# Attention and expert layer on 8 cores: queries projected earlier in a quad, a cast moved to ScalarE, means kept as sums

## The chip, the cores and the metric

The kernel runs on the 8 cores of one Trainium2 chip, one launch, with no exchange between the cores. The time is the device time in microseconds (us) of the slowest core. Engines are called as the profile calls them: PE is TensorE (PEld its weight loads), DVE VectorE, ACT ScalarE, POOL GpSimd, SP SyncE, which here only issues transfers.

## What is computed

```python
# x: (2, 1024, 128); 16 heads of 64, one key/value head shared by all, causal, with one null key
q = (ln(x) @ Wq).reshape(b, n, 16, 64).transpose(0, 2, 1, 3) * 64 ** -0.5
kv = concatenate([null_kv, ln(x) @ Wkv])          # keys and values are the same
sim = where(causal_mask, -inf, q @ kv.T)
out = (softmax(sim) @ kv) .reshape(b, n, 1024) @ Wout
x = x + ln(out)
# feed-forward: 8 experts, the best 2 weighed by their softmax scores, and one shared expert
h = ln(x); comb = top-2 of softmax(h @ gate_w.T)
y = sum_e comb[:, e] * (silu(h @ w1[e]) * (h @ w3[e]) @ w2[e]) + shared(h)
x = x + ln(y)                                      # ln: (x - mean) / sqrt(var + 1e-5)
```

## The kernel before

Each core takes 256 of the tokens of one batch (every fourth) and all 1024 keys of it. Precision is kept by splitting values into a high part in a reduced fp32 format and a low part, the rest: `q_split` holds the high queries in rows 0 to 63 and the low ones in rows 64 to 127.

The 16 heads go through attention in four **quads** of four heads, quad 0 to quad 3. A quad consists of steps: 6 in quad 0, 5 each in quads 1 and 2, 6 in quad 3. They are numbered through (`s`: quad 0 is 0 to 5, quad 1 is 6 to 10, quad 2 is 11 to 15). For each step PE makes scores into `scores` (`score(s)`: lines L816, L820, L823), ACT takes the exponential into `probs` or `psums` (L638, L645), and PE multiplies these with the values into `o_ps` (`weigh(s)`, L872). POOL adds the probabilities up for the denominators (`add_up`, L413).

Between these steps PE does the preparation of the *next* quad, by a table (`FILL`, and `FIRST_FILL` for quad 0), whose entries stand under the position of the step in its quad:

- "max": one of 14 units (0 to 13) that finds the largest score of each query: a matmul into a bank of `misc` (L772, a mask by L775), and a reduction by DVE (L1165). After the last, DVE joins them into `m_all` (L1173).
- "mt": PE turns `m_all` (L783) and DVE spreads it over rows of `q_hi` (`spread_rows`, L1187). The low matmuls of `score` of the next quad need these rows.
- "q": the projection of the queries of the quad after the next (`queries`, 6 matmuls, L754), which ACT copies out as high parts (`high_queries`, two at L548) and DVE finishes as low parts (`low_queries`, two at L1156).
- "den": denominators (L789), from which DVE makes factors and scales the heads (`normalize`, L1195 to L1211).

"max", "mt", "q" and "den" take turns on the three banks of `misc` in the order of the table. PE waits (`take`) until the use three places earlier has been read: for a "max" by its reduction, for a "q" by `low_queries`. In the step at hand the first two entries stand between `score(s + 1)` and `weigh(s)`, the others behind `weigh(s)`; in a quad's last step all stand ahead of `score(s + 1)`.

Every engine runs its instructions in the order written. DVE works through the table in its order; ahead of quad 1's entries it makes the means of `wout_sb` and of `x_sb` (`find_mean`: a sum, L1225, and a scaling, L1226, each). In quad 1, ahead of `normalize`, it casts the selection matrix into `sel` (L1308); that matrix lies in `heads_out`, which `normalize` writes. After quad 2 it subtracts the means (`without_mean`, L1229).

## Time and profile before

| what | us |
|---|---|
| median of 2 runs (145.12 and 146.13) | 145.62 |
| the profiled execution, time | 146.26 |
| span of its slowest core, core 0 | 144.5 |
| spans of cores 1 to 7 | 144.0, 137.9, 142.0, 143.5, 140.1, 143.2, 140.8 |
| mean granted TensorE clock of cores 0 to 7, of full speed | 0.928, 0.928, 0.962, 0.951, 0.939, 0.958, 0.939, 0.958 |
| PE busy, core 0 | 126.8 (88% of the span) |
| DVE, ACT, POOL busy, core 0 | 96.2, 79.6, 78.2 |

The span runs from the first to the last instruction of a core. The granted clock is 1.00 at 2.4 GHz and 0.50 at 1.2 GHz. In the timelines below, times are us from the span's start, a name such as `misc` stands for all of its buffers, and the number in square brackets is the idle time of the engine ahead of the row, with the instruction that ended it; "x2" says that a row joins two instructions, and a matmul's time overlaps that of the next. A row of windows gives a stretch, its length, the busy time and count of PE, PEld, DVE, ACT and POOL, then the granted clock, the share of the DMA engines and GB/s. Most measurements of this kernel lie within 0.7 us of each other.

### The profile page before, as it was taken

What the parts mean: (1) busy time and instruction counts of PE and PEld (TensorE: products, weight loads), DVE (VectorE), ACT (ScalarE), POOL (GpSimd) and SP (SyncE); (2) the same over time, 40 slices, a digit from 0 to 9 for tenths busy, and PEclk for the clock granted to TensorE, in tenths of its full rate; (3) what the DMA queues carried; (4) which work ended last, traced back from release to release, by engine and by line L of the source; (5) the groups of instructions that cost most, each with busy time, mean ns of one, the idle gap of its engine ahead of it and who ended that gap; (6) DMA issues with size and microseconds to landing.
All of it is one profiled execution on the core that took longest, in us unless ns stands there. A gap on an engine that the chain in (4) does not pass through costs nothing.

```text
span 144.5 us, 2359 instructions; the slowest of 8 cores (137.9 to 144.5 us)
## 1 busy us (share of the span) xinstructions
PE 126.8 (88%) x815; PEld 88.0 (61%) x815; DVE 96.2 (67%) x221; ACT 79.6 (55%) x169; POOL 78.2 (54%) x80
## 2 busy tenths in 40 slices
PE   7409999989999499895899899999979999999980
PEld 2106656656665356463276456676849888999960
DVE  6358456685779825799326788377475746799942
ACT  4046776775447051438304935516277778796672
POOL 6020650595998537880077690925950099565900
PEclk9955999999999758999559999999999999999999
DMA  3799993053030300000000000000000000000001
GB/s 74 140 299 273 293 299 95 2 124 93 0 107 7 107 0 0 0 0 0 5 0 2 0 0 0 0 5 0 0 2 5 0 0 0 5 2 0 0 0 36
DMA packets 6429, 7.13 MB, mean 49 GB/s; under 512 B 362, under 2 KB 5546, under 8 KB 6418
## 3 DMA queue, kind: packets, MB, share of 16 engines
q1 hardware_dynamic: 6418, 6.99, 17.9%
q8 instruction: 6, 0.10, 0.3%
q14 instruction: 5, 0.04, 0.1%
HBM read 6.86 MB, written 0.13 MB: 48 GB/s over the span
## 4 chain that ended last, share of the span: by engine, by line
PE 59%; DVE 15%; POOL 7%; issue 6%; DMA 5%; ACT 5%; SPq 1%; POOLq 1%; DVEq 0%
PE misc L772 10%; PE o_ps L872 9%; POOL probs L516 7%; PE scores L816 6%; PE scores L1077 6%; PE scores L820 5%; DMA wide_sb<-wide_f 5%; DVE q_split L1156 3%; PE misc L872 2%; DVE sel L1308 2%; DVE m_part L1165 2%; PE misc L775 2%; PE scores L929 2%; PE misc L1110 1%; DVE x_mean L1226 1%
## 5 line engine op out<-in xcount | busy, mean ns | idle before, releaser
L413 POOL TENSOR_TENSOR psums<-psums,probs 128x512 f32<-128x512 f32 (+6 forms) x27 | 29.9, 1106 | 23.1 <-issue 11.6
L1165 DVE TENSOR_REDUCE m_part<-misc 128x1 f32<-128x258 f32 (+5 forms) x56 | 25.7, 497 | 19.3 <-PE misc L775 14.0
L645 ACT ACTIVATE probs<-scores 128x512 f32<-128x512 f32 (+3 forms) x20 | 15.3, 768 | 27.4 <-PE scores L823 21.5
L772 PE MATMUL misc<-keys_both,q_split 128*128 128x384 f32 (+10 forms) x56 | 20.6, 427 | 5.1 <-DVE q_split L1156 2.9
L516 POOL TENSOR_TENSOR probs<-probs,comb_wide 128x256 f32<-128x256 f32 x22 | 17.8, 835 | 13.0 <-ACT comb_wide L715 8.7
L772 PEld LDWEIGHTS misc<-keys_both,q_split 128*128 128x128 f32 (+1 forms) x56 | 11.7, 221 | 11.5 <-issue 3.6
L816 PE MATMUL scores<-q_split,keys_both 128*128 128x512 f32 (+3 forms) x48 | 18.2, 409 | 0.0
L820 PE MATMUL scores<-q_hi,keys_both 128*128 128x512 f32 (+3 forms) x48 | 16.9, 379 | 0.0
L1378 DVE TENSOR_TENSOR q_split<-probs,q_hi 128x256 fp32r<-128x256 f32 (+1 forms) x24 | 14.1, 608 | 3.0 <-ACT q_hi L703 3.0
L461 POOL TENSOR_TENSOR wu_lo<-wu_raw,wu_hi 128x752 fp32r<-128x752 f32 x8 | 14.3, 1792 | 3.0 <-ACT wu_hi L559 3.0
L872 PE MATMUL o_ps<-probs,v_sb 128*64 128x256 f32 (+6 forms) x108 | 13.9, 373 | 0.0
L872 PEld LDWEIGHTS o_ps<-probs,v_sb 128*64 128x64 f32 x108 | 7.1, 142 | 6.8 <-issue 5.2
L1372 DVE TENSOR_TENSOR probs<-xk_sb,scores 128x256 f32<-128x256 f32 (+1 forms) x23 | 9.2, 410 | 2.2 <-ACT xk_sb L692 2.2
L816 PEld LDWEIGHTS scores<-q_split,keys_both 128*128 128x128 f32 x48 | 9.7, 211 | 1.2 <-issue 0.4
L703 ACT ACTIVATE q_hi<-probs 128x256 fp32r<-128x256 f32 (+1 forms) x24 | 9.4, 412 | 1.6 <-POOL probs L516 1.6
L820 PEld LDWEIGHTS scores<-q_hi,keys_both 128*128 128x128 f32 x48 | 9.9, 209 | 0.5 <-issue 0.2
L1077 PE MATMUL scores<-xo_hi,wu_hi 128*128 128x256 f32 (+1 forms) x46 | 9.8, 295 | 0.0
L692 ACT ACTIVATE xk_sb<-scores 128x256 f32<-128x256 f32 (+1 forms) x23 | 8.5, 377 | 1.7 <-PE scores L1077 1.3
L1077 PE MATMUL scores<-xo_lo,wu_hi 128*128 128x256 f32 (+1 forms) x46 | 9.2, 282 | 0.0
L1077 PE MATMUL scores<-xo_hi,wu_lo 128*128 128x256 f32 (+1 forms) x46 | 9.2, 280 | 0.0
L638 ACT ACTIVATE psums<-scores 128x512 f32<-128x512 f32 (+1 forms) x6 | 4.4, 740 | 7.0 <-PE scores L823 3.7
L537 ACT ACT_TABLE_LOAD x6 | 7.7, 1283 | 0.8 <-PEq L1465 0.7
(193 smaller groups left out, 267.2 us busy)
## 6 DMA issues: line engine op xcount, KB each, us to landing
wu_raw<-w_up SPq DMA_DIRECT2D x8, 376.0 KB, 6.2
wout_sb<-wout SPq DMA_DIRECT2D x1, 512.0 KB, 9.5
psums<-wq SPq DMA_DIRECT2D x1, 384.0 KB, 7.2
heads_out<-select SPq DMA_DIRECT2D x1, 280.0 KB
xk_sb<-x_keys SPq DMA_DIRECT2D x2, 128.0 KB, 3.2
xk_sb<-x_keys SPq DMA_DIRECT2D x1, 256.0 KB, 6.2
wide_sb<-wide_f SPq DMA_DIRECT2D x1, 136.5 KB, 6.7
psums<-wq SPq DMA_DIRECT2D x1, 128.0 KB, 7.0
```

What stands on the lines that cost most here:

```text
L413: eng.tensor_tensor(acc, acc, probs[:, step_no[s] % NPB, off:off + w], ALU.add).then_inc(summed, 1)
L461: pool.tensor_tensor(wu_lo[:, :, chunk(c)], wu_raw[:, c % NRAW, :, :], wu_hi[:, :, chunk(c)].bitcast(F32), ALU.subtract).then_inc(up_low, 1)
L516: pool.tensor_tensor(hidden[0:rows, i % NH, :], hidden[0:rows, i % NH, :], comb_wide[0:rows, gate, :], ALU.mult).then_inc(scaled, 1)
L645: done = act.activation(probs[:, step_no[s] % NPB, 0:total(parts) - first], step_cols(s)[:, first:total(parts)], ACT.Exp)
L703: act.activation(hidden_hi[0:rows, i % NHS, :], hidden[0:rows, i % NH, :], ACT.Copy).then_inc(hidden_high, 1)
L772: mm = pe.matmul(bank[:, 0:n], q_split[rows, q % QB, g * P:(g + 1) * P], k_hi[rows, c0:c0 + n], start=True, stop=True)
L816: pe.matmul(dst, k_hi[:, kb * P:(kb + 1) * P], q_split[:, q % QB, cols], start=first, stop=False, skip_group_check=True)
L820: mm = pe.matmul(dst, k_lo[:, kb * P:(kb + 1) * P], q_hi[:, par, cols], start=False, stop=True, skip_group_check=True)
L872: mm = pe.matmul(bank[odd * DH:(odd + 1) * DH, dst], v_sb[:, kb, :], parity_of(src, odd), start=kb == 0 and (t0 == 0 or q == QUADS - 1), s ...
L1077: mm = pe.matmul(up_bank(i)[0:rows, m, :], weights[:, m, c0:c0 + rows], tokens[:], start=m == 0 and weights is wu_hi and tokens is xo_hi, ...
L1165: dve.tensor_reduce(m_part[:, g, slot:slot + 1], misc[:, use_no["max", q, i] % MB, 0:n], AX_X, ALU.max).then_inc(unit_max, 1)
L1378: dve.tensor_tensor(hidden_lo[0:rows, i % NHS, :], hidden[0:rows, i % NH, :], hidden_hi[0:rows, i % NHS, :].bitcast(F32), ALU.subtract).th ...
```

## The change

Three things are changed.

1. In quad 0 the "q" entry goes from the last step to the fourth (position 3), behind its five "max" entries. In quad 1 it goes from the last step to the second (position 1). Quad 2 has no such entry. ACT copies the high parts one step later than the projection, at that step's place behind the exponentials. DVE does the low parts two entries later than the table has them (`LOW_LATER`).
2. The cast into `sel` goes from DVE to ACT, behind the exponentials of step 5 (`SEL_AT`).
3. DVE no longer scales the sums. The subtraction multiplies them by -1/128 itself and adds the source. ACT makes `x_mean` from `x_sum`, which POOL needs at the end, behind the table load ahead of the projections' squares.

```diff
--- before.py
+++ after.py
@@ -162,10 +162,10 @@
 
 
     MB = 3
-    FIRST_FILL = {1: ["max"] * 3, 2: ["max"] * 5, 3: ["max"] * 5, 4: ["max"] * 1, 5: ["mt", "q"]}
+    FIRST_FILL = {1: ["max"] * 3, 2: ["max"] * 5, 3: ["max"] * 5 + ["q"], 4: ["max"] * 1, 5: ["mt"]}
 
     WARM = (12, 3, 1, 8, 3, 1)
-    FILL = {0: ["max"] * 4, 1: ["max"] * 5, 2: ["max"] * 5, 3: ["mt", "den", "q"], 4: []}
+    FILL = {0: ["max"] * 4, 1: ["max"] * 5 + ["q"], 2: ["max"] * 5, 3: ["mt", "den"], 4: []}
 
     def fill_of(q):
         if q == QUADS - 1:
@@ -251,9 +251,9 @@
 
         gate_hi, gate_lo = sb("gate_hi", [P, E], F32R), sb("gate_lo", [P, E], F32R)
 
-        x_mean, x_rest = sb("x_mean", [P, TB, 1]), sb("x_rest", [P, TB, D])
+        x_sum, x_mean, x_rest = sb("x_sum", [P, TB, 1]), sb("x_mean", [P, TB, 1]), sb("x_rest", [P, TB, D])
         x1_rest, x1 = sb("x1_rest", [P, TB, D]), sb("x1", [P, TB, D])
-        w_mean, take_mean = sb("w_mean", [P, PAIRS, 1]), sb("take_mean", [P, P])
+        w_sum, take_mean = sb("w_sum", [P, PAIRS, 1]), sb("take_mean", [P, P])
         squares, square_sum = sb("squares", [P, D]), sb("square_sum", [P, 3 * TB])
         logits, rest, comb = sb("logits", [P, TB, E]), sb("rest", [P, TB, E]), sb("comb", [P, TB, E])
         top, low = sb("top", [P, TB, 8]), sb("low", [P, TB])
@@ -301,6 +301,7 @@
         rstd_ready, shift_ready, norm_act = sem("rstd_ready"), sem("shift_ready"), sem("norm_act")
         wout_centered, squared = sem("wout_centered"), sem("squared")
         x1_ready, x1_done = sem("x1_ready"), sem("x1_done")
+        x_summed, mean_ready = sem("x_summed"), sem("mean_ready")
         eps_ready, tables_set = sem("eps_ready"), sem("tables_set")
         turned, t_high, t_low = sem("turned"), sem("t_high"), sem("t_low")
         consts_ready, weights_high, weights_low = sem("consts_ready"), sem("weights_high"), sem("weights_low")
@@ -378,7 +379,7 @@
         COPY_AT = 2
         UP_BANKS, WIDEN_AT = 4, 6
         FIRST_AT = (8, 9, 12)
-        LAG = 10
+        LAG, SEL_AT, LOW_LATER = 10, 5, 2
 
 
         SPLIT_LAG, SPLIT_END, CLOSING = 7, 3, 6
@@ -505,6 +506,7 @@
 
 
             pool.wait_ge(x1_ready, TB)
+            pool.wait_ge(mean_ready, 1)
             pool.tensor_tensor(x1[:], x1_rest[:], x_mean[:].broadcast_to([P, TB, D]), ALU.add).then_inc(x1_done, 1)
 
 
@@ -653,11 +655,12 @@
                 if pos == 0 and q:
                     act.wait_ge(av_done, s)
                     take_heads(q - 1, o_ps[:], o_sb[:, (q - 1) % 2, :])
-                ahead = pos == start[q + 1] - start[q] - 1
-                due = fill_of(q).get(pos, [])[:None if ahead else 2] + fill_of(q).get(pos - 1, [])[2:]
-                for kind, of, _ in due:
+                for kind, of, _ in fill_of(q).get(pos - 1, []):
                     if kind == "q":
                         high_queries(of)
+                if s == SEL_AT:
+                    act.wait_ge(sel_loaded, 16)
+                    act.activation(sel[:].rearrange("e g n -> e (g n)"), sel_raw, ACT.Copy).then_inc(sel_ready, 1)
                 if pos == COPY_AT and q < QUADS - 1:
                     copy_queries(q + 1)
                 for c in HIGH_AT.get(s, ()):
@@ -668,6 +671,8 @@
                     high_queries(1)
 
             load_table(2, ACT.Sqrt)
+            act.wait_ge(x_summed, 1)
+            act.activation(x_mean[:], x_sum[:], ACT.Copy, scale=1.0 / D).then_inc(mean_ready, 1)
 
             for t in range(TB):
                 act.wait_ge(proj_filled, t + 1)
@@ -1220,13 +1225,9 @@
                 normalize(QUADS - 1 + t, DEN_LAST, half, slice(PAIRS - 2, PAIRS), slice(t * P, (t + 1) * P),
                           O_BANKS[t][:, half], False)
 
-            def find_mean(mean, src):
-
-                link(dve.tensor_reduce(mean, src, AX_X, ALU.add))
-                link(dve.tensor_scalar(mean, mean, 1.0 / D, None, ALU.mult))
-
-            def without_mean(dst, src, mean, rows):
-                return dve.tensor_tensor(dst, src, mean.broadcast_to([P, rows, D]), ALU.subtract)
+            def without_mean(dst, src, total, rows):
+                return dve.scalar_tensor_tensor(out=dst, in0=total.broadcast_to([P, rows, D]), scalar=-1.0 / D, in1=src,
+                                                op0=ALU.mult, op1=ALU.add)
 
 
             link(dve.memset(k_lo[DH:P, :].bitcast(F32), 0.0))
@@ -1287,26 +1288,27 @@
                 if q == 1:
 
                     dve.wait_ge(wout_loaded, 16)
-                    find_mean(w_mean[:], wout_sb[:])
+                    link(dve.tensor_reduce(w_sum[:], wout_sb[:], AX_X, ALU.add))
                     dve.wait_ge(own_loaded, 16)
-                    find_mean(x_mean[:], x_sb[:])
-                for pos in range(start[q + 1] - start[q]):
-                    for kind, of, i in fill_of(q).get(pos, []):
-                        if kind == "q":
-                            low_queries(of)
-                        elif kind == "max":
-                            maxima(of, i)
-                            if i == U - 1:
-                                whole_maxima(of)
-                        elif kind == "mt":
-                            for half in range(2):
-                                spread_rows(of, half)
-                        elif kind == "den":
-                            if of == 0:
-
-                                dve.wait_ge(sel_loaded, 16)
-                                dve.tensor_copy(sel[:].rearrange("e g n -> e (g n)"), sel_raw).then_inc(sel_ready, 1)
-                            normalize_quad(of)
+                    dve.tensor_reduce(x_sum[:], x_sb[:], AX_X, ALU.add).then_inc(x_summed, 1)
+                    dve.wait_ge(x_summed, 1)
+                work = [use for pos, made in sorted(fill_of(q).items()) for use in made]
+                for use in [use for use in work if use[0] == "q"]:
+
+                    at = work.index(use)
+                    work.insert(at + LOW_LATER, work.pop(at))
+                for kind, of, i in work:
+                    if kind == "q":
+                        low_queries(of)
+                    elif kind == "max":
+                        maxima(of, i)
+                        if i == U - 1:
+                            whole_maxima(of)
+                    elif kind == "mt":
+                        for half in range(2):
+                            spread_rows(of, half)
+                    elif kind == "den":
+                        normalize_quad(of)
 
             def reciprocals(n, done, end):
                 dve.wait_ge(sqrt_done, done)
@@ -1325,8 +1327,8 @@
                                   ).then_inc(norm_done, 1)
 
 
-            without_mean(wout_sb[:], wout_sb[:], w_mean[:], PAIRS).then_inc(wout_centered, 1)
-            link(without_mean(x_rest[:], x_sb[:], x_mean[:], TB))
+            without_mean(wout_sb[:], wout_sb[:], w_sum[:], PAIRS).then_inc(wout_centered, 1)
+            link(without_mean(x_rest[:], x_sb[:], x_sum[:], TB))
             link(dve.tensor_scalar(take_mean[:], ident, -1.0 / D, None, ALU.add))
 
             normalize_quad(QUADS - 2)
```

The order of instructions on **PE at the turn from quad 0 to quad 1**: unit 13 of the maxima, `weigh(4)`, "mt", then "q", and the scores of quad 1 (L816, L820). Before:

```order
L772 MATMUL misc<-keys_both,q_split 128x258
L775 MATMUL misc<-wideb_sb 128x130
L872 MATMUL o_ps<-probs,v_sb 64x256 x2
L872 MATMUL o_ps<-probs,v_sb 64x128 x2
L783 MATMUL misc<-wide_sb,m_all 8x128
L754 MATMUL misc<-early 128x256 x6
L816 MATMUL scores<-q_split,keys_both 128x512 x2
L820 MATMUL scores<-q_hi,keys_both 128x512
```

After:

```order
L777 MATMUL misc<-keys_both,q_split 128x258
L780 MATMUL misc<-wideb_sb 128x130
L877 MATMUL o_ps<-probs,v_sb 64x256 x2
L877 MATMUL o_ps<-probs,v_sb 64x128 x2
L788 MATMUL misc<-wide_sb,m_all 8x128
L821 MATMUL scores<-q_split,keys_both 128x512 x2
L825 MATMUL scores<-q_hi,keys_both 128x512
```

The six matmuls of `queries(2)` no longer stand between the turned maxima and the scores that need them spread; they stand ahead of `score(5)`, behind unit 12.

**PE in quad 1, second step**: units 6 to 8, and the scores of the fourth step. Before:

```order
L772 MATMUL misc<-keys_both,q_split 128x258
L775 MATMUL misc<-wideb_sb 128x130
L772 MATMUL misc<-keys_both,q_split 128x384
L772 MATMUL misc<-keys_both,q_split 128x386
L775 MATMUL misc<-wideb_sb 128x130
L816 MATMUL scores<-q_split,keys_both 128x512
L820 MATMUL scores<-q_hi,keys_both 128x512
```

After:

```order
L777 MATMUL misc<-keys_both,q_split 128x258
L780 MATMUL misc<-wideb_sb 128x130
L777 MATMUL misc<-keys_both,q_split 128x384
L777 MATMUL misc<-keys_both,q_split 128x386
L780 MATMUL misc<-wideb_sb 128x130
L759 MATMUL misc<-early 128x256 x6
L821 MATMUL scores<-q_split,keys_both 128x512
L825 MATMUL scores<-q_hi,keys_both 128x512
```

`queries(3)` now stands behind unit 8. Of the three banks, the third use behind it is unit 11, behind `weigh(8)`, and that one waits for `low_queries(3)`.

**DVE in quad 1**: from the sums to the scaled heads. Before:

```order
L1225 TENSOR_REDUCE w_mean<-wout_sb 128x8
L1226 TENSOR_SCALAR w_mean<-w_mean 128x8
L1225 TENSOR_REDUCE x_mean<-x_sb 128x2
L1226 TENSOR_SCALAR x_mean<-x_mean 128x2
L1165 TENSOR_REDUCE m_part<-misc 128x1 x14
L1173 TENSOR_REDUCE m_all<-m_part 128x8
L1187 TENSOR_TENSOR q_hi<-misc,wide_sb 8x512 x2
L1308 CAST sel<-heads_out 40x1792
L1195 STREAM_TRANSPOSE den_t<-misc 128x512
L1197 RECIPROCAL inv_16<-den_t 128x16
L1200 STREAM_TRANSPOSE inv<-inv_16 128x512
L1211 TENSOR_TENSOR heads_out<-o_sb,inv 128x512
L1156 TENSOR_TENSOR q_split<-misc,q_split 64x2x8x32 x2
```

After:

```order
L1291 TENSOR_REDUCE w_sum<-wout_sb 128x8
L1293 TENSOR_REDUCE x_sum<-x_sb 128x2
L1170 TENSOR_REDUCE m_part<-misc 128x1 x11
L1161 TENSOR_TENSOR q_split<-misc,q_split 64x2x8x32 x2
L1170 TENSOR_REDUCE m_part<-misc 128x1 x3
L1178 TENSOR_REDUCE m_all<-m_part 128x8
L1192 TENSOR_TENSOR q_hi<-misc,wide_sb 8x512 x2
L1200 STREAM_TRANSPOSE den_t<-misc 128x512
L1202 RECIPROCAL inv_16<-den_t 128x16
L1205 STREAM_TRANSPOSE inv<-inv_16 128x512
L1216 TENSOR_TENSOR heads_out<-o_sb,inv 128x512
```

Two scalings, the cast and the low queries at the end are gone; the low queries stand behind eleven of the fourteen reductions.

## Rows read from the trace of the kernel before

**Rows 1.** Timeline of PE, core 0: start, us, operation, [idle before, releaser].

```profile
48.95 0.58 PE L772 MATMUL misc<-keys_both,q_split 128*128 128x256 f32 x1 [2.18 <-DVE m_part L1165]
...
60.65 0.38 PE L783 MATMUL misc<-wide_sb,m_all 128*8 128x128 f32 x2 [0.55 <-DVE m_all L1173]
...
69.33 0.48 PE L772 MATMUL misc<-keys_both,q_split 128*128 128x130 f32 x1 [2.27 <-DVE q_split L1156]
...
82.97 0.39 PE L783 MATMUL misc<-wide_sb,m_all 128*8 128x128 f32 x2 [0.55 <-DVE m_all L1173]
```

**Rows 2.** The page, core 0, 40 equal slices of 3.6 us: granted clock in tenths, GB/s.

```profile
PEclk9955999999999758999559999999999999999999
...
GB/s 74 140 299 273 293 299 95 2 124 93 0 107 7 107 0 0 0 0 0 5 0 2 0 0 0 0 5 0 0 2 5 0 0 0 5 2 0 0 0 36
```

**Rows 3.** Windows, core 7, the stretch with the second wait.

```profile
66.00:78.00 12.00, 9.72 (x63) 5.97 (x62) 7.82 (x16) 6.94 (x8) 6.31 (x5) 1.00 0.01 2
```

**Rows 4.** Timeline of DVE, core 0, turns of quads 0 and 1.

```profile
40.76 1.29 DVE L1187 TENSOR_TENSOR q_hi<-misc,wide_sb 8x512 fp32r<-8x512 f32 x2 [0.48 <-PE misc L783]
42.30 1.41 DVE L1156 TENSOR_TENSOR q_split<-misc,q_split 64x512 fp32r<-64x512 f32 x2 [0.25 <-ACT q_split L548]
43.74 1.22 DVE L1225 TENSOR_REDUCE w_mean<-wout_sb 128x8 f32<-128x1024 f32 x1
45.00 1.01 DVE L1226 TENSOR_SCALAR w_mean<-w_mean 128x8 f32<-128x8 f32 x1
46.04 0.42 DVE L1225 TENSOR_REDUCE x_mean<-x_sb 128x2 f32<-128x256 f32 x1
46.49 2.07 DVE L1226 TENSOR_SCALAR x_mean<-x_mean 128x2 f32<-128x2 f32 x1
...
62.39 2.93 DVE L1308 CAST sel<-heads_out 40x1792 fp32r<-40x1792 f32 x1
```

**Rows 5.** Timeline of POOL, core 0.

```profile
46.47 2.60 POOL L413 TENSOR_TENSOR psums<-psums,probs 128x896 f32<-128x896 f32 x2 [0.49 <-ACT probs L645]
...
62.58 1.79 POOL L461 TENSOR_TENSOR wu_lo<-wu_raw,wu_hi 128x752 fp32r<-128x752 f32 x1
```

**Rows 6.** Timeline of DVE, core 2.

```profile
60.68 1.08 DVE L1308 CAST sel<-heads_out 40x1792 fp32r<-40x1792 f32 x1
...
73.15 1.16 DVE L1165 TENSOR_REDUCE m_part<-misc 128x1 f32<-128x512 f32 x2 [0.70 <-PE misc L772]
```

**Rows 7.** Timeline of PE, core 2, quad 2.

```profile
65.77 0.33 PE L772 MATMUL misc<-keys_both,q_split 128*128 128x130 f32 x1 [0.43 <-DVE q_split L1156]
...
67.69 0.36 PE L772 MATMUL misc<-keys_both,q_split 128*128 128x256 f32 x1
...
74.30 0.74 PE L772 MATMUL misc<-keys_both,q_split 128*128 128x384 f32 x3
...
76.40 0.39 PE L783 MATMUL misc<-wide_sb,m_all 128*8 128x128 f32 x2 [0.54 <-DVE m_all L1173]
```

**Rows 8.** Timeline of PE, core 3, quad 2.

```profile
68.25 0.33 PE L772 MATMUL misc<-keys_both,q_split 128*128 128x130 f32 x1 [2.30 <-DVE q_split L1156]
...
80.46 0.39 PE L783 MATMUL misc<-wide_sb,m_all 128*8 128x128 f32 x2 [0.54 <-DVE m_all L1173]
```

**Rows 9.** Timeline of PE, core 0, turn of quad 0 to 1.

```profile
40.65 0.99 PE L754 MATMUL misc<-early 128*128 128x256 f32 x6
...
42.21 0.48 PE L820 MATMUL scores<-q_hi,keys_both 128*128 128x512 f32 x1
```

**Rows 10.** Timeline of ACT, core 0.

```profile
52.57 1.04 ACT L554 ACTIVATE q_hi<-q_split 64x1024 fp32r<-64x1024 f32 x1
...
103.86 0.28 ACT L528 ACTIVATE squares<-misc 128x128 f32<-128x128 f32 x1 [2.61 <-PE misc L920]
```

**Rows 11.** Timeline of DVE, core 0, quad 3.

```profile
94.00 2.10 DVE L413 TENSOR_TENSOR psums<-psums,probs 128x512 f32<-128x512 f32 x2 [2.23 <-ACT probs L645]
```

**Rows 12.** Timeline of PE, core 7.

```profile
49.63 0.39 PE L772 MATMUL misc<-keys_both,q_split 128*128 128x256 f32 x1 [2.18 <-DVE m_part L1165]
```

## The prediction

> **What bounds the kernel now.** I read the chain of work that ended last, then PE's timeline for its idle gaps, then the granted clock, core by core. PE is busy for 126.8 of 144.5 us on the slowest core and carries 59% of the chain, so what counts is where PE stands still and where it runs slow. Between 40 and 84 us it stands still for long at two places only. At 46.77 it waits 2.18 us ahead of unit 3 of quad 2's maxima, for DVE to read unit 0 out of its bank. At 67.06 it waits 2.27 us ahead of unit 0 of quad 3's maxima, for DVE's low queries [rows 1]. Behind the first wait the clock falls, on core 0 to digits of 7, 5 and 8 from 47 to 58 us, and behind the second to 5 and 5 from 69 to 76 [rows 2]. The first fall is on all eight cores. The second is on five of them (0, 1, 3, 4 and 6); on core 7, for one, the clock stays at 1.00 [rows 3]. So a wait costs its own length and, afterwards, a slow stretch.
>
> The size of the slow stretch comes from pairs of cores. From unit 0 to the turned maxima, quad 2 takes 82.97 - 69.33 = 13.64 us on core 0 [rows 1], 80.46 - 68.25 = 12.21 on core 3 [rows 8] and 76.40 - 65.77 = 10.63 on core 2 [rows 7], which stays at full clock. A fall costs 3.0 or 1.6 us. Quad 1 gives the same: 60.65 - 48.95 = 11.70 on core 0 [rows 1], while its pattern from unit 3 on takes 76.40 - 67.69 = 8.71 at full clock [rows 7], again 3.0.
>
> What makes DVE late is in its own row. At the first place, behind the low queries, it sums `wout_sb` (1.22) and `x_sb` (0.42) and scales 8 and 2 numbers in 1.01 and 2.07 us. The 2.07 is no work: it ends inside POOL's additions that started at 46.47 [rows 4, 5]. At the second it casts `sel` in 2.93 us on core 0, beside a POOL subtraction from 62.58 to 64.37, but in 1.08 on core 2, where PE's wait is only 0.43 [rows 4 to 7].
>
> **The change, step by step, on core 0.**
>
> *The scalings leave DVE.* Minus 1.01 + 2.07 = 3.08 us there [rows 4].
>
> *The projection in quad 0 moves up.* It is the same 0.9 us of PE work (six matmuls, 0.99 with overlap [rows 9]), so it costs nothing in sum, but it was a cover. Before, it ran while DVE spread the rows (1.29 us from 40.76 [rows 4]); the scores behind it started almost unhindered, the second low one at 42.21, 1.88 after the turned maxima at 40.33 (the projection's row starts at 40.65 [rows 9]). Now the turned maxima come 0.9 later, and PE must wait out the spread: the rows are complete 0.43 + 1.29 = 1.72 after them, and the second low matmul follows at 1.77, where 0.95 would do without the wait. The projection's own bank is that of unit 10, just being reduced: a wait between 0 and 0.58 (a large reduction, half of 1.16 [rows 6]), I take 0.3. Together PE is 0.9 + 0.3 - 0.1 = 1.1 us later at this turn. The bounds are 0.7 and 1.5.
>
> *Is unit 3 still late?* PE would come to it at 46.77 + 1.1 = 47.9. DVE ends the spread at 43.3, does the low queries (1.41, the high parts are long ready) until 44.7, the two sums until 46.4, and unit 0 until 46.8. So the wait is gone with 1.1 us to spare. Gain at unit 3: 48.95 - 47.9 = 1.05 us, and with no wait no fall of the clock: 8.7 instead of 11.7 us to the turned maxima.
>
> *The projection in quad 1 moves up.* Again 0.9 us of PE in another place, with a small wait for its bank (0.2). But it takes one of three banks, and the third use behind it, unit 11, needs `low_queries(3)`. On DVE these stand behind units 9 and 10. At full clock (core 2's quad 2 is the pattern) DVE ends units 9 and 10 at 73.15 + 1.16 = 74.31, just when PE is ready for unit 11, at 74.30 [rows 6, 7]. Now 1.41 of low queries come between: 74.31 + 1.41 + 0.08 = 75.80. **This is a new wait of 1.5 us.** ACT doesn't add to it: its two copies take 1.2 and are done by then, and `copy_queries` behind them (1.04 [rows 10]) only delays an exponential that PE needs a `weigh` later. In bounds: 1.2 to 1.9. Queued behind the waiting unit 11 on PE are units 12 and 13, the scores and the turned maxima; behind the low queries on DVE, their reductions. All of them move with it.
>
> *Turn from quad 1 to 2.* The cast and the low queries leave DVE (2.93 + 1.41), the projection leaves PE (0.9). The spread ends before the scores need it, since the denominators and a `weigh` stand between. From the turned maxima to unit 0 it was 69.33 - 60.65 = 8.68, less the wait of 2.27, less 0.9: 5.5 us.
>
> *The cast on ACT.* 1792 columns, from 1.04 for 1024 [rows 10]: about 1.7 us, at most 2. It stands ahead of the exponentials of step 6, whose scores are ready only about 1.1 us later than before, at the place where ACT used to copy queries for 1.2. The selection matrix is issued ahead of the second chunk of `wu_raw`, among the first transfers, and these are through at 25 us, where the slice from 25.3 to 28.9 shows 2 GB/s [rows 2], long before 42. Cost nothing; without this cover, up to 0.5.
>
> *The rest.* ACT's `x_mean` needs 0.2 to 0.3 us where ACT is idle for 2.61 before the squares [rows 10]. The fused subtractions pass over the same 1024 and 256 columns as the sums, which take 1.22 and 0.42 [rows 4]; if the fused form took twice as long, 1.6 more in all, DVE still has 2.23 idle behind them [rows 11]. Nothing, except that they can't gain either.
>
> **The sum.** The turned maxima of quad 2 come at 47.9 + 8.7 (rest of quad 1) + 0.9 + 0.2 (projection) + 1.5 (new wait) + 5.5 (turn) + 10.6 (quad 2 at full clock) = 75.3, against 82.97: 7.6 us earlier with rounding. Behind it nothing changes, and the clock's digits stay at 9 to the end [rows 2]: core 0's span becomes 136.9. The slowest core is then one that starts late; core 7 reaches unit 3 at 49.63, 0.68 behind core 0 [rows 12, 1]: 137.6. Around the span lie 146.26 - 144.5 = 1.76 us, which makes 139.4; the profiled execution was 0.64 above the median of the runs shown, so 138.7 on their scale.
>
> That holds if the clock stays up. The new wait of 1.5 lies between 0.55, behind which it never fell [rows 1], and 2.18, behind which it fell everywhere. With eight cores and the slowest counting, one late core that falls is enough. I take one fall at the smaller price, 1.6: **140.3 us**.
>
> A page's rule says otherwise. The Trainium skill, "TensorE: Matmul & The Clock Gate", Part 1: The HAM clock gate, has the slower level come back only after a time in which PE did nothing at all, a longer one than a short gap. The trace doesn't agree: 2.18 us of idleness were enough on all cores here. By that rule the new wait would leave the clock alone, which is the rival that follows.
>
> **The rivals.**
>
> *The clock stays up on every core*: 138.7. For it: it stayed up on cores 5 and 7 behind a wait of 2.27, a longer one. Against: on four or five other cores it didn't. 0.25. The forecast itself, one fall of 1.6 on a late core: 0.45.
>
> *The new wait costs the long fall, or a second fall comes behind the exposed spread at the turn of quad 0*: 138.7 + 3.0 = 141.7, or up to 143.3 with 1.6 more. 0.17.
>
> *The change does not free DVE in time*: the sums stay ahead of unit 0, and if the spread or the low queries are over 1.1 us later than worked out, unit 3 waits again, about 1 us, with a fall: 140.3 + 1 + 1.6 = 142.9, to 145 with the long one. For it: the 1.1 is the difference of long sums. 0.09.
>
> *Slower: the clock falls oftener.* There are more waits now, though shorter: the spread at the turn of quad 0, the projection's bank, the 1.5 in quad 1, and 0.55 ahead of each turned maxima. My gain of 7.6 is 6.0 of clock. Each long fall takes 3.0 back; two give 144.7, and from the third on the kernel is slower: 138.7 + 9.0 = 147.7. Against: none fell behind 0.55. 0.04.
>
> **How the numbers follow.** The likeliest time is 140.3. The range must leave out at most 0.2: from 138.2 (the clock up, the small waits at their lower bounds) to 142.9, where the rival of DVE in time begins. About 2%, 2.9 us, is what a measurement of this kernel can tell from no change. Faster by more, under 142.7: the forecast, the first rival and nearly all of the second, 0.85. Within 2%: 0.11. Slower by over 2%: 0.04.
>
> **What would show it.** In the changed kernel's profile: no wait of DVE's at unit 3 and none at unit 0 of quad 3; a wait of about 1.5 us ahead of unit 11 in quad 1 for `low_queries`; the second low score matmul of quad 1 about 1 us later than 42.21; ACT's cast at 1.7 us and no exponential late by it; a granted clock below 1.00 behind the new wait on some cores only. I would be wrong if the wait at unit 11 is much shorter or PE waits for ACT there, if unit 3 still waits, or if the clock falls in places with waits under 1 us.

## The result, and the profile after

| | us, median (range) | runs |
|---|---|---|
| before | 145.65 (144.17 to 146.55) | 10 |
| changed | 140.04 (139.05 to 140.4) | 11 |

The ratio is 0.961, with a 95% interval from 0.9564 to 0.9655: the changed kernel takes 5.6 us less. The forecast of 140.3 is 0.3 us off, and most of its steps can be found in the timelines at about their forecast times. The experiments then show that the gains were booked to the wrong parts of the change: the sums alone, or the cast alone, bring more than all three edits together, and the moves alone bring as much.

Three of the executions in the tables of this document (one each of the kernel before, h_both and ab_both) took 8 to 12% longer, with a lower granted clock on one die; they count in the medians and ranges, and the ratios leave them out.

The profiled execution took 140.01 us. Its slowest core is core 3, and the times below are core 0's unless another is named; core 0 began its first maxima 0.52 us earlier than before (30.40 against 30.92), so 0.5 is to be added where a time is set against rows 1 to 10.

PE, core 0, timeline: start, us, operation, and idle time with what ended it. It answers to [rows 1, 9]:

```profile
38.05 0.99 PE L759 MATMUL misc<-early 128*128 128x256 f32 x6 [0.25 <-DVE m_part L1170]
...
41.03 0.39 PE L788 MATMUL misc<-wide_sb,m_all 128*8 128x128 f32 x2
...
42.29 0.48 PE L825 MATMUL scores<-q_hi,keys_both 128*128 128x512 f32 x1 [0.21 <-DVE q_hi L1192]
...
42.81 0.49 PE L825 MATMUL scores<-q_hi,keys_both 128*128 128x512 f32 x1
...
47.19 0.36 PE L777 MATMUL misc<-keys_both,q_split 128*128 128x256 f32 x1
...
56.30 0.73 PE L777 MATMUL misc<-keys_both,q_split 128*128 128x384 f32 x3 [1.43 <-DVE q_split L1161]
...
58.40 0.39 PE L788 MATMUL misc<-wide_sb,m_all 128*8 128x128 f32 x2 [0.55 <-DVE m_all L1178]
...
65.56 0.31 PE L777 MATMUL misc<-keys_both,q_split 128*128 128x130 f32 x1
...
76.16 0.39 PE L788 MATMUL misc<-wide_sb,m_all 128*8 128x128 f32 x2 [0.54 <-DVE m_all L1178]
```

The reader is to see what is missing: no bracket at 47.19 (unit 3, 2.18 before) and none at 65.56 (unit 0 of the next quad, 2.27 before). In their place stands one wait, 1.43 ahead of unit 11 at 56.30. It is on all eight cores, at 1.42 to 1.44.

DVE, core 0, which answers to [rows 4]:

```profile
42.78 1.41 DVE L1161 TENSOR_TENSOR q_split<-misc,q_split 64x512 fp32r<-64x512 f32 x2
44.22 1.22 DVE L1291 TENSOR_REDUCE w_sum<-wout_sb 128x8 f32<-128x1024 f32 x1
45.48 0.42 DVE L1293 TENSOR_REDUCE x_sum<-x_sb 128x2 f32<-128x256 f32 x1
45.93 0.62 DVE L1170 TENSOR_REDUCE m_part<-misc 128x1 f32<-128x130 f32 x2
...
53.64 1.16 DVE L1170 TENSOR_REDUCE m_part<-misc 128x1 f32<-128x512 f32 x2 [1.68 <-PE misc L777]
54.83 1.41 DVE L1161 TENSOR_TENSOR q_split<-misc,q_split 64x512 fp32r<-64x512 f32 x2
```

The low queries at 54.83 end at 56.24, and unit 11 starts 0.06 later: that is the new wait. Ahead of 53.64 DVE was idle for 1.68 us; the 1.41 of low queries would have fitted there, had they stood before the two reductions.

The cast of the selection, now on ACT, is the row that answers to DVE's 2.93 and 1.08 [rows 4, 6]:

```profile
41.60 1.68 ACT L663 ACTIVATE sel<-heads_out 40x1792 fp32r<-40x1792 f32 x1
```

The granted clock, on the page, core 3, 40 slices of 3.5 us, against [rows 2]:

```profile
PEclk9965899999999999959999999999999999999999
```

Behind the start of the kernel (the 6, 5 and 8 of the first five slices) one digit of 5 is left. It stands behind the wait at unit 11. Five cores (0, 2, 3, 5, 6) have this fall, cores 1, 4 and 7 don't. What it costs is read from core 7, which kept its clock:

```profile
57.67 0.73 PE L777 MATMUL misc<-keys_both,q_split 128*128 128x384 f32 x3 [1.43 <-DVE q_split L1161]
59.77 0.39 PE L788 MATMUL misc<-wide_sb,m_all 128*8 128x128 f32 x2 [0.55 <-DVE m_all L1178]
...
75.89 0.39 PE L788 MATMUL misc<-wide_sb,m_all 128*8 128x128 f32 x2 [0.55 <-DVE m_all L1178]
```

From unit 11 to the second turned maxima core 7 takes 75.89 - 57.67 = 18.22 us, core 0 takes 76.16 - 56.30 = 19.86: the fall costs 1.6 us.

### The profile page after: what moved, and what is told of

The parts are those of the page before. It is cut to its first block, busy times and chain, and to the rows that moved or that the text cites. A ratio compares the mean times of both kernels' runs of the same rounds, so it can differ in the third digit from the quotient of the medians.

```text
span 138.2 us, 2359 instructions; the slowest of 8 cores (135.1 to 138.2 us)
## 1 busy us (share of the span) xinstructions
PE 122.7 (89%) x815; PEld 84.9 (61%) x815; DVE 90.1 (65%) x218; ACT 81.3 (59%) x171; POOL 78.1 (57%) x80
## 4 chain that ended last, share of the span: by engine, by line
PE 65%; DVE 8%; POOL 8%; issue 6%; DMA 5%; ACT 4%; SPq 1%; POOLq 1%; DVEq 0%
PE o_ps L877 10%; PE misc L777 9%; POOL probs L518 8%; PE scores L821 7%; PE scores L825 6%; PE scores L1082 6%; DMA wide_sb<-wide_f 5%; DVE m_part L1170 3%; PE misc L794 3%; PE misc L877 2%; PE misc L759 2%; PE misc L780 2%; PE scores L934 2%; DVE q_split L1161 2%; PE scores L828 2%
## 5 line engine op out<-in xcount | busy, mean ns | idle before, releaser
L777 PE MATMUL misc<-keys_both,q_split 128*128 128x384 f32 (+10 forms) x56 | 18.1, 385 | 2.1 <-DVE q_split L1161 2.1
L821 PE MATMUL scores<-q_split,keys_both 128*128 128x512 f32 (+3 forms) x48 | 17.2, 389 | 0.0
L825 PE MATMUL scores<-q_hi,keys_both 128*128 128x512 f32 (+3 forms) x48 | 16.0, 360 | 0.2 <-DVE q_hi L1192 0.2
L777 PEld LDWEIGHTS misc<-keys_both,q_split 128*128 128x128 f32 (+1 forms) x56 | 10.1, 193 | 7.4 <-issue 3.0
L825 PEld LDWEIGHTS scores<-q_hi,keys_both 128*128 128x128 f32 x48 | 9.1, 191 | 1.2 <-issue 0.9
L821 PEld LDWEIGHTS scores<-q_split,keys_both 128*128 128x128 f32 x48 | 8.8, 193 | 1.7 <-issue 0.9
```

What stands on the lines that cost most here:

```text
L777: mm = pe.matmul(bank[:, 0:n], q_split[rows, q % QB, g * P:(g + 1) * P], k_hi[rows, c0:c0 + n], start=True, stop=True)
L821: pe.matmul(dst, k_hi[:, kb * P:(kb + 1) * P], q_split[:, q % QB, cols], start=first, stop=False, skip_group_check=True)
L825: mm = pe.matmul(dst, k_lo[:, kb * P:(kb + 1) * P], q_hi[:, par, cols], start=False, stop=True, skip_group_check=True)
```

## The experiments

Kernels with the same time of before ran in one group, on one chip, and share those runs.

| kernel | us, median | before | ratio (95%) |
|---|---|---|---|
| a_sums | 136.76 | 145.38 | 0.9421 (0.938 to 0.9462) |
| b_cast | 137.54 | 145.38 | 0.9457 (0.9386 to 0.9527) |
| c_moves | 139.29 | 145.38 | 0.9607 (0.9546 to 0.9668) |
| d_low_now | 137.01 | 145.38 | 0.9435 (0.9372 to 0.9498) |
| e_warm | 138.51 | 145.36 | 0.9529 (0.9495 to 0.9564) |
| f_before_warm | 140.31 | 145.36 | 0.9658 (0.9624 to 0.9693) |
| g_q0_back | 137.64 | 145.36 | 0.9461 (0.9393 to 0.9528) |
| h_both | 136.09 | 145.36 | 0.9355 (0.9314 to 0.9396) |
| k_order | 136.88 | 145.4 | 0.9428 (0.9376 to 0.948) |
| w_only | 137.01 | 145.4 | 0.9429 (0.9371 to 0.9488) |
| x_only | 137.07 | 145.4 | 0.9442 (0.9388 to 0.9497) |
| ab_both | 137.05 | 145.4 | 0.9438 (0.938 to 0.9495) |

### The three parts, one at a time

**a_sums**: the kernel before with only the sums. The subtraction and ACT's `x_mean` are as in the change; the cut shows only DVE's lines.

```diff
-                    find_mean(w_mean[:], wout_sb[:])
+                    link(dve.tensor_reduce(w_sum[:], wout_sb[:], AX_X, ALU.add))
-                    find_mean(x_mean[:], x_sb[:])
+                    dve.tensor_reduce(x_sum[:], x_sb[:], AX_X, ALU.add).then_inc(x_summed, 1)
```

> The kernel before with only the means changed (sums kept, scaled in the subtraction, x_mean on ScalarE). Theory of the late DVE: 3.1 us leave DVE ahead of unit 0, so the wait of 2.18 at unit 3 of quad 2's maxima is gone and with it the first fall of the clock; the second wait (2.3) and its fall stay. 145.65 - 2.2 - 1.6 to 3.0: about 141.3 (140.5 to 142.2). Rival, that the moved projections are what pays: over 144.5.

**b_cast**: the kernel before with only the cast on ACT.

```diff
+                if s == SEL_AT:
+                    act.activation(sel[:]..., sel_raw, ACT.Copy).then_inc(sel_ready, 1)
-                                dve.tensor_copy(sel[:]..., sel_raw).then_inc(sel_ready, 1)
```

> The kernel before with only the cast of the selection on ScalarE. Theory of the late DVE: the wait at unit 3 stays at 2.18 with its fall; ahead of unit 0 of quad 3, DVE is 2.9 earlier on cores where the cast ran beside POOL, and the wait of 2.3 and its fall are gone. 145.65 - 2.3 - 1.6 to 3.0: about 141.4 (140.5 to 143). Rival, the cast now holds the exponentials of step 6 on ScalarE and PE waits there instead: 143.5 to 145.

**c_moves**: the kernel before with only the projections and what hangs on them (ACT's high parts, DVE's low parts) moved; the cut shows the two tables.

```diff
-    FIRST_FILL = {..., 3: ["max"] * 5, 4: ["max"] * 1, 5: ["mt", "q"]}
+    FIRST_FILL = {..., 3: ["max"] * 5 + ["q"], 4: ["max"] * 1, 5: ["mt"]}
-    FILL = {..., 1: ["max"] * 5, 2: ["max"] * 5, 3: ["mt", "den", "q"], 4: []}
+    FILL = {..., 1: ["max"] * 5 + ["q"], 2: ["max"] * 5, 3: ["mt", "den"], 4: []}
```

> The kernel before with only the projections moved (and the low halves two entries later). Theory: the turn of quad 0 loses its cover (+0.9), the wait at unit 3 stays near 2.0, a wait at unit 11 of quad 1 comes (0.5 to 1.4), the wait at unit 0 of quad 3 goes (-2.3) with its fall: about 143.3 (142 to 145). Rival, that the moves carry the gain of the whole change: 141 or less.

They gave 136.76, 137.54 and 139.29 us. All three expectations missed, all to the same side, by 4.5, 3.9 and 4.0 us. Each part alone removes the wait at unit 3, though two of them leave the scalings where they were. Their rows say why. First POOL of the kernel before, core 0, in a window that ends at 48.5, so that the first of the two additions in [rows 5] stands alone:

```profile
46.47 2.07 POOL L413 TENSOR_TENSOR psums<-psums,probs 128x896 f32<-128x896 f32 x1 [0.49 <-ACT probs L645]
```

It ends at 48.54, the scaling that came up at 46.49 ends at 48.56 [rows 4]. The scaling of two numbers came up 0.02 us behind the addition and stood until its end. On all eight cores the addition is first, by 0.02 to 0.06 us. Now b_cast, core 0, its DVE, POOL and PE in turn:

```profile
44.54 1.03 DVE L1229 TENSOR_SCALAR w_mean<-w_mean 128x8 f32<-128x8 f32 x1
45.61 0.42 DVE L1228 TENSOR_REDUCE x_mean<-x_sb 128x2 f32<-128x256 f32 x1
46.06 0.17 DVE L1229 TENSOR_SCALAR x_mean<-x_mean 128x2 f32<-128x2 f32 x1
```

```profile
43.77 1.77 POOL L461 TENSOR_TENSOR wu_lo<-wu_raw,wu_hi 128x752 fp32r<-128x752 f32 x1
46.92 2.65 POOL L413 TENSOR_TENSOR psums<-psums,probs 128x896 f32<-128x896 f32 x2 [1.38 <-ACT probs L645]
```

```profile
45.70 1.08 PE L875 MATMUL o_ps<-psums,v_sb 128*64 128x512 f32 x4 [0.83 <-ACT o_sb L576]
```

The same 2-element scaling takes 0.17 us. ACT's cast made its exponential and so POOL's addition 0.9 us later, and the scaling slipped through ahead of it. (The 8-element one still ends with POOL's subtraction, at 45.54 and 45.57.) The cast itself costs PE 0.83 at the copy of the heads, where the prediction had allowed up to 0.5 without its cover. In c_moves the turn of quad 0 is later, with the same effect:

```profile
45.48 0.42 DVE L1223 TENSOR_REDUCE x_mean<-x_sb 128x2 f32<-128x256 f32 x1
45.93 0.17 DVE L1224 TENSOR_SCALAR x_mean<-x_mean 128x2 f32<-128x2 f32 x1
...
59.93 2.73 DVE L1310 CAST sel<-heads_out 40x1792 fp32r<-40x1792 f32 x1
```

Its cast is held too (2.73), but with the low queries gone from behind it nobody waits. The wait at unit 11 is in c_moves as in the changed kernel, 1.43 on every core, and the clock fell behind it on two cores.

In a_sums, the second wait shrank as well, from 2.27 to 0.96, with the cast still on DVE. In the kernel before, the cast had come up just behind another POOL operation, one of 32 columns with a subtraction queued behind it. POOL, core 0 and core 2 (the casts are in [rows 4, 6], at 62.39 and 60.68):

```profile
62.35 0.26 POOL L488 TENSOR_TENSOR psums<-psums,probs_edge 8x32 f32<-8x32 f32 x1
...
60.70 1.20 POOL L488 TENSOR_TENSOR psums<-psums,probs_edge 8x32 f32<-8x32 f32 x1
```

On core 0 the cast is 0.04 us behind, stands for both POOL operations and takes 2.93; on core 2 it is 0.02 us ahead, takes 1.08, and POOL's operation is the one that stands. The other six cores are as core 0, 0.02 to 0.05 us behind and 2.92 to 2.96 long. Now a_sums, its DVE, POOL and PE, core 0:

```profile
57.07 1.60 DVE L1309 CAST sel<-heads_out 40x1792 fp32r<-40x1792 f32 x1
```

```profile
56.46 1.27 POOL L414 TENSOR_TENSOR psums<-psums,probs 128x512 f32<-128x512 f32 x1 [0.17 <-POOL psums L414]
57.81 1.00 POOL L489 TENSOR_TENSOR psums<-psums,probs_edge 8x32 f32<-8x32 f32 x1
```

```profile
62.68 0.33 PE L776 MATMUL misc<-keys_both,q_split 128*128 128x130 f32 x1 [0.96 <-DVE q_split L1160]
```

With quad 1 at full clock the cast comes up earlier in POOL's row of work, beside the addition that ends at 57.73. It stands for the rest of that one, goes ahead of the 32-column operation and takes 1.60 instead of 2.93; now POOL's operation is the one held (1.00, and 0.26 in the kernel before). 2.93 - 1.60 = 1.33 on DVE, 2.27 - 0.96 = 1.31 on PE. Behind 0.96 no core's clock fell. So in the kernel before, the first collision made the first wait, the first fall, over half of the second wait and the second fall, and a_sums ends the row of dominoes at its first piece. That the first fall, and not the first wait, shifts the cast into the second collision is shown by f_before_warm below.

### Is it the instant, or the work?

The sharpest test leaves out nothing. **k_order** is the kernel before with the same four DVE instructions in another order:

```diff
-  reduce w_mean; scale w_mean; reduce x_mean; scale x_mean
+  reduce w_mean; reduce x_mean; scale w_mean; scale x_mean
```

> The kernel before with every instruction kept and only the order of four DVE instructions changed: both reductions of the means first, then both scalings. Theory 1 (an instant decides: a scaling that comes up while POOL is at an addition stands until POOL is free, and before, the 2-element one came up 0.02 us into POOL's 2.6 us addition of 896 columns): the first scaling now comes up at 45.46 on core 0's scale and waits for POOL's operation that ends at 45.97 (some 0.7 us in its row), the second comes up near 46.2, ahead of the addition at 46.47, and takes 0.17; unit 3 of quad 1 doesn't wait, the clock stays at 1.00 there, and the kernel goes like the one with the sums: 136.8 us (136.3 to 137.8), 8 to 9 us below the kernel before, with nothing taken out. Theory 2 (the prediction's: the price is that of the work on DVE's line): as much work in the same place, 145 us.

**w_only** and **x_only** take out one scaling each; x_only the 2.07, w_only the 1.01. The subtraction of what stays a sum is the fused one, and in x_only ACT makes `x_mean`; the cut shows only DVE's sums.

```diff
-                    find_mean(w_mean[:], wout_sb[:])                              # w_only
+                    link(dve.tensor_reduce(w_mean[:], wout_sb[:], AX_X, ALU.add))
-                    find_mean(x_mean[:], x_sb[:])                                 # x_only
+                    dve.tensor_reduce(x_sum[:], x_sb[:], AX_X, ALU.add).then_inc(x_summed, 1)
```

> The kernel before with only w_mean kept as a sum (the 8-element scaling of 1.01 us is gone, the 2-element one of 2.07 us stays). Theory 1 (an instant decides): the 2-element scaling comes up 1.03 us earlier, at 45.46, inside POOL's operation that ends at 45.97, stands 0.5 to 0.7 us, and the addition at 46.47 meets nothing: 136.8 us (136.3 to 137.8). Theory 2 (the durations are the operations' own): the 2.07 us stays and DVE is 1.03 us earlier; the wait of 2.18 us at unit 3 shrinks to 1.15, the clock may still fall as after the 1.43 us wait of the changed kernel: 141 to 144 us.

> The kernel before with only x_mean kept as a sum (the scaling of 2.07 us is gone, the one of 1.01 us stays). Theory 1: 136.8 us (136.3 to 137.8), like the kernel with both sums, since this one hold made the wait at unit 3, and that wait the first fall of the clock. Theory 2 (each part has its own price): the 2.07 us of its row in front of unit 3, with the clock behind it one stretch (1.6 us), so 142 us.

Measured: 136.88, 137.01 and 137.07 us, against 136.76 with both gone. Four kernels, one time; the theory that a part costs its row's duration gave 145, 141 to 144 and 142. k_order, core 0, DVE and POOL:

```profile
43.38 0.42 DVE L1292 TENSOR_REDUCE x_mean<-x_sb 128x2 f32<-128x256 f32 x1
43.84 0.57 DVE L1293 TENSOR_SCALAR w_mean<-w_mean 128x8 f32<-128x8 f32 x1
44.45 0.17 DVE L1294 TENSOR_SCALAR x_mean<-x_mean 128x2 f32<-128x2 f32 x1
```

```profile
42.60 1.78 POOL L461 TENSOR_TENSOR wu_lo<-wu_raw,wu_hi 128x752 fp32r<-128x752 f32 x1
44.87 2.64 POOL L413 TENSOR_TENSOR psums<-psums,probs 128x896 f32<-128x896 f32 x2 [0.49 <-ACT probs L645]
```

The first scaling stands until POOL's subtraction ends at 44.38; the second uses the gap of 0.49 us ahead of the addition. In w_only the 2-element scaling comes up inside that subtraction and takes 0.57 to 0.59 on the eight cores; core 0:

```profile
45.40 0.57 DVE L1226 TENSOR_SCALAR x_mean<-x_mean 128x2 f32<-128x2 f32 x1
```

POOL's idle time ahead of the addition is 0.49 us in all three, as in [rows 5].

### What the clock is worth

**f_before_warm** is the kernel before with ten matmuls of no use ahead of each of the two waiting maxima; **e_warm** is the changed kernel with six ahead of unit 11.

```diff
+                        if (of, i) == (2, 3):                # f_before_warm
+                            keep_warm(10, scores[:, 0, 1, :])
+                        elif (of, i) == (3, 0):
+                            pe.wait_ge(probs_ready, s + 1)
+                            keep_warm(10, scores[:, 1, 1, :])
+                    if (q, pos) == (1, 2):                   # e_warm
+                        keep_warm(6, scores[:, 0, 1, :])
```

> The kernel before with ten such matmuls in each of its two long waits (ahead of unit 3 of quad 2's and of unit 0 of quad 3's maxima). Theory: both waits stay as long, but the clock does not fall: 6.0 us of the slowest core's 144.5 were clock, other late cores lost 3.2 to 4.6, so 145.65 - 4 to 6: about 140.8 (139.7 to 142). Rival, that the clock is a minor part: 144 or more.

> The changed kernel with six matmuls of 512 columns of no use (into a free bank of scores) ahead of unit 11 of quad 1, so that PE is busy where it waited 1.43 us. Theory: DVE sets the moment of unit 11 as before, but the clock stays at 1.00: 140.04 - 1.6 = 138.4 (138 to 139). Rival, that the wait is not what lowers the clock, or the slow stretch costs nothing on the path: 140.

140.31 and 138.51 us: both times as expected, and no clock falls behind the filled waits on any core. In f_before_warm the held scaling is still there and unit 3 is as late as ever. DVE and PE, core 0:

```profile
45.29 2.06 DVE L1231 TENSOR_SCALAR x_mean<-x_mean 128x2 f32<-128x2 f32 x1
```

```profile
45.39 2.32 PE L929 MATMUL scores<-key_scale 128*128 128x512 bf16 x10
47.73 0.39 PE L772 MATMUL misc<-keys_both,q_split 128*128 128x256 f32 x1
```

The second wait did not stay, as had been expected, but lost its collision. DVE, POOL and PE, core 0:

```profile
58.22 1.52 DVE L1313 CAST sel<-heads_out 40x1792 fp32r<-40x1792 f32 x1
...
62.29 1.41 DVE L1161 TENSOR_TENSOR q_split<-misc,q_split 64x512 fp32r<-64x512 f32 x2
```

```profile
57.53 1.27 POOL L413 TENSOR_TENSOR psums<-psums,probs 128x512 f32<-128x512 f32 x1 [0.17 <-POOL psums L413]
58.88 1.01 POOL L488 TENSOR_TENSOR psums<-psums,probs_edge 8x32 f32<-8x32 f32 x1
```

```profile
62.73 2.32 PE L929 MATMUL scores<-key_scale 128*128 128x512 bf16 x10
64.70 0.41 PE L772 MATMUL misc<-keys_both,q_split 128*128 128x130 f32 x1
```

The cast takes 1.52 or 1.53 on all eight cores, about as in a_sums, though the wait at unit 3 is there. So it is the slow clock behind the first wait that brings the cast and POOL's 32-column operation together. The low queries end at 63.70, so unit 0 would have waited some 0.9 us; the ten matmuls hold it until 64.70, about 0.9 too long.

So the 5.05 us between before and f_before_warm are not the clock alone. From the start of PE's last matmul ahead of the wait to unit 0 it is 69.33 - 66.83 = 2.50 in before and 64.70 - 62.66 = 2.04 here (core 0), which leaves an estimate of 4.6 for the clock, one fall of 3.0 and one of 1.6. The other two terms of the 8.6 us between before and a_sums are the wait at unit 3, 2.18, and the 1.31 of the second wait. Together they make 8.1; the last 0.5 is not assigned. In the changed kernel the one fall costs 140.04 - 138.51 = 1.5, where the pair of cores above says 1.6.

### What the moves cost

**d_low_now** puts the low queries ahead of units 9 and 10 in quad 1. **g_q0_back** puts quad 0's projection back to the quad's end, with its low parts at once behind it on DVE, and ACT's cast ahead of its high parts. **h_both** does both. The cuts show the tables and the shift.

```diff
-        LAG, SEL_AT, LOW_LATER = 10, 5, 2                       # d_low_now
+        LAG, SEL_AT, LOW_LATER = 10, 5, (2, 0, 0)
-    FIRST_FILL = {..., 3: ["max"] * 5 + ["q"], ..., 5: ["mt"]}   # g_q0_back
+    FIRST_FILL = {..., 3: ["max"] * 5, ..., 5: ["mt", "q"]}
```

> The changed kernel with the low queries of quad 1 not behind units 9 and 10 on DVE but ahead of them. Theory: they run while DVE was idle 1.68 us, unit 11 finds its bank free, the wait of 1.43 and the fall of 1.6 behind it go: 140.04 - 3.0 = 137.0 (136.5 to 137.8). Rival: DVE then waits for ScalarE's high parts and units 9 and 10 are reduced so late that PE waits at unit 12 or 13 as long: 139.5 or more.

> The changed kernel with quad 0's projection back in its last step (the cast ahead of its high parts on ScalarE); quad 1's stays moved. Theory: it covers the spread of the rows again, all later work comes 1.1 us earlier, DVE still reaches unit 0 in time: 140.04 - 1.1 = 138.9 (138.5 to 139.4). Rival, that the low queries then come late and unit 3 waits: 140 or more.

> The last one and the low queries of quad 1 ahead of units 9 and 10 together. Theory: the gains add, 140.04 - 1.1 - 3.0 = 135.9 (135.3 to 136.8), and no fall of the clock between 20 and 130 us on any core. Rival: they do not add, over 137.

137.01, 137.64 and 136.09 us; the first and the third as expected, g_q0_back 1.3 below its expectation of 138.9. d_low_now is 3.0 below the changed kernel, as much as 1.43 of wait and 1.5 or 1.6 of clock, and its profile has neither. g_q0_back was to gain the lost cover, 1.1, and gained 2.4: the wait of 1.43 is still on all its cores, but in its profile no clock fell behind it, which is about the rest. h_both has neither wait, and is the fastest of all by its median; three of its four executions took 135.69, 135.88 and 136.30.

**ab_both** is the kernel before with the sums and the cast on ACT together, no projection moved (both diffs above).

> The kernel before with the sums and with the cast on ScalarE, and no projection moved. Measured singly they gave 136.76 and 137.54 us. Theory 1 (the sums take the wait at unit 3, the cast the 0.96 us that was left at unit 0 of quad 2, but ACT's cast puts 0.83 us on the copy of the heads at 45.7): 136.76 - 0.96 + 0.83 = 136.6 us if that wait comes back, 135.8 if the new timing hides it. Theory 2 (gains add): 145.4 - 8.6 - 7.9 = 129 us.

137.05 us, where 136.6 was expected: within the measurement the same as a_sums alone. The cast took away the 0.96 at unit 0 and brought 0.84 at the copy of the heads:

```profile
45.14 1.08 PE L879 MATMUL o_ps<-psums,v_sb 128*64 128x512 f32 x4 [0.84 <-ACT o_sb L578]
```

**A version that beats both kernels.** Ten of the twelve kernels lie below the changed one, c_moves and f_before_warm are level with it. h_both is 9.3 us below before and 4 below the changed kernel. Against k_order, which edits only the order of four instructions, it is 0.8 ahead by medians, but the two ran in different groups and their intervals overlap.

## Why the prediction came out right, and where it did not

**The two waits vanish; unit 3 has time to spare.** Right. The reductions from 45.93 on, unit 0's first among them, end at 46.55, and unit 3 starts at 47.19: at least 0.64 us to spare, where the text had 1.1 for unit 0 alone (the row joins units 0 and 1).

**Turn of quad 0.** Predicted 0.3 for the bank and 1.77 from the turned maxima to the second low score matmul; measured 0.25 and 42.81 - 41.03 = 1.78. Unit 3 was forecast for 47.9; 47.19 + 0.52 is 47.7.

**The new wait.** Predicted 1.5, measured 1.43, for the reason given, and with the queue behind it as named.

**ACT.** Predicted 1.7 for the cast, measured 1.68, with nothing late by it in this kernel. The bound for a missing cover, 0.5, was too low: b_cast and ab_both measured 0.83 and 0.84.

**The sum.** 75.3 was forecast for quad 2's turned maxima at full clock. Core 0 has 76.16 + 0.52 - 1.6 = 75.1. The slowest core was to span 137.6 without a fall; core 7, late and unfallen, spans 137.2, and core 3 with its fall 138.2.

**Luck in the last 0.3 us.** With its fall the slowest core was to span 137.6 + 1.6 = 139.2, and spans 138.2, since the latest core did not fall and an earlier one did. The other error goes the other way: 0.64 had been taken off because the profiled execution of before lay that far above the median, and the one of the changed kernel lies at its median (140.01 and 140.04). The two nearly cancel.

**One fall at 1.6 on a late core.** Right in size. On the likelihood the text was too sure of one core: five fell here, two in c_moves, none in g_q0_back, behind the same 1.43 us.

**What failed: the prices of the parts.** The prediction gave the gain at unit 3 as 1.05 us plus 3.0 of clock to "the scalings leave DVE", minus 3.08 us of DVE's work, and the second wait with its fall to "the cast and the low queries leave DVE". The expectations for the parts, built on these prices, were 141.3, 141.4 and 143.3, where the chip gave 136.76, 137.54 and 139.29. It had read the 2.07 as a hold by POOL, rightly, but then booked it as a cost of the scaling, that goes when the scaling goes. k_order shows that it is a cost of the instant: with the work kept and its order changed, all of it goes. And the second wait was treated as independent of the first; a_sums shows that over half of it (1.31 of 2.27), and its fall, follow from the first. The total came out because in the whole change every route to those gains is taken at once, so that it did not matter to which part they were booked, and the terms that remain (cover, wait at unit 11, fall) were sized rightly. Read in the light of the parts, the change is one removed collision, worth 8.6 us in a_sums, and 3.0 us given back by the moves (ab_both without them 137.05, with them 140.04).

The lock is also in the Trainium skill, "SBUF — State Buffer", section "SBUF: two separate sides": the port pair that VectorE and GpSimd share goes whole to the one that starts first, for its full instruction. The rows agree in both directions: 2.07 for two numbers behind POOL's addition, 0.17 ahead of it, and POOL's 0.26 turned to 1.00 behind DVE's cast. TENSOR_REDUCE at 46.04 in [rows 4] took the same 0.42 on every core of every kernel here, inside a POOL subtraction (a_sums, k_order) or between POOL's operations (before), which is what the page's section "Who interferes with whom" says of reductions.

**What stays open.** Why the clock falls behind 1.43 us on five cores of the changed kernel, on two of c_moves and, in its one profile, on none of g_q0_back. The wait ends between 54.4 and 57.7 us in the first two and between 54.1 and 56.0 in the third, fallen and unfallen cores among one another, so the hour alone doesn't sort them, and no run here tells what does. It is open, too, how the slow clock shifts POOL's and DVE's work against each other so that the cast and the 32-column operation meet within 0.05 us on all eight cores; the runs show only that it does. And it stays open how much of the 0.8 us between h_both and k_order is real.

## What to carry to other kernels

A tiny DVE operation with a duration far over that of its like is a collision, and its price is not its row but everything that starts from it: here 1.9 us of hold (2.07 less 0.17) became the 8.3 us that x_only brings. Before such work is rewritten or moved to another engine, try the cheapest edit that shifts its start: another order of neighbouring instructions gave the whole gain. And test the parts of a change singly even when their sum comes out as forecast, since a second cure for the same ill brings nothing and may cost, as the moved projections did.

## What the runs showed of the hardware

- A scaling of 2 elements takes 0.17 us free and 2.04 to 2.07 when it comes up 0.02 to 0.06 us behind the start of a POOL addition of 896 columns (all eight cores of before).
- Which of the two engines stands is settled by 0.02 us: the cast took 1.08 us when it began 0.02 ahead of POOL's 32-column operation (core 2 of before, POOL 1.20), and 2.92 to 2.96 when it began 0.02 to 0.05 behind it (the other seven).
- A copy of 1792 columns over 40 partitions takes 1.68 us on ACT; on DVE 1.08 when it was first, 1.60 and 1.52 when it came up beside the end of a POOL addition (a_sums, f_before_warm), 2.73 and 2.93 behind a POOL operation and a subtraction.
- The granted clock fell to its lower level of 1.2 GHz behind PE waits of 1.43 us (five cores of eight of the changed kernel, two of c_moves, none of g_q0_back). In the profiles of a_sums, b_cast, d_low_now, h_both, k_order, w_only, x_only and ab_both, whose longest waits in that stretch are 0.96, it was 1.00 on every core from 40 to 110 us. Ten matmuls of no use, 2.32 us in their row, in each of two waits kept it at 2.4 GHz on all cores. The Trainium skill, "TensorE: Matmul & The Clock Gate", Part 1: The HAM clock gate, asks for a longer idleness before the slower level comes back; the rows above do not bear that out.
